# Attention kernel: ScalarE splits the next input at the head of a unit, VectorE makes the low part after its output or operand tile

## The chip, the cores and the metric

The kernel runs on one core of a Trainium2 chip. A core has TensorE (PE in the profile; its weight loads are PEld), VectorE (DVE), ScalarE (ACT), GpSimd (POOL) and SyncE (SP), which here issues every DMA. Each engine works through its own list of instructions in order and waits at semaphores for the others. The metric is the device time of one execution in microseconds. The kernel before took 4039.3 us as the median of three runs (4038.45 to 4039.53).

## The reference

The input `x` has shape (16, 512, 32, 32): 16 batches, 512 channels, 1024 positions. Cut to what matters:

```python
xr = x.reshape(B, C, S).transpose(0, 2, 1)
qkv = (xr @ w_qkv + b_qkv).reshape(B, S, 8, 3 * d_k)      # d_k = 64
q, k, v = jnp.split(qkv, 3, axis=-1)
attn = jnp.einsum('bihd,bjhd->bijh', q, k) * d_k ** -0.5
attn = jax.nn.softmax(attn, axis=2)
out = jnp.einsum('bijh,bjhd->bihd', attn, v).reshape(B, S, 512)
out = out @ w_proj + b_proj
return out.transpose(0, 2, 1).reshape(B, C, H, W) + x
```

## The kernel before, in words

Every fp32 operand of the large products is split into a high part, rounded to the matmul's type (`_h`), and a low part, the rest (`_l`). A product is then three matmuls: high by high, high by low, low by high.

A batch is 64 units, eight heads of eight units. `bodies` emits the units for batches 0 to 15 and a last round that only drains. In one unit PE does, in this order: four matmuls of transposed scores into the ring `st` (L471, L473); two of plain scores into `s1` (L419), from which DVE takes the row maxima for a head that comes later (`nm`, L658); half a *group* of six matmuls (12 of half the width for `v`) into the one bank `ps_g` (L397 or L413); in every fourth unit two that add up the probabilities (L518, L519); and the four matmuls of probabilities by values of the unit before, into `ps_o` (L531, L533). A unit with a group of six and no sums is 16 matmuls long, the commonest case.

A group takes two units and is one of three kinds by the table `GROUP`: `qk` (queries and keys of a later head), `v`, or `out` (the projection of the batch before). Before PE begins a group, it waits until the bank was emptied: after a `qk` group for `l_done` (DVE's `qk_l`, L636), after an `out` group for `out_ready` (DVE's `stage`, L734). The `qk` groups of units 50/51 and 52/53 belong to head 0 of the next batch (`head == HEADS`), and read the next input; the one that begins in unit 52 also waits for the last low part of it (`x_low`).

ACT makes four exponentials per unit (L592 to `p`, L595 to `p_h`), POOL the two low parts `p_l` (L760), DVE adds the probabilities to `acc` (L655) and takes the maxima. At a half's end (units 44 and 48 among others) ACT copies `acc` to `acc_h` (L611), and in the next unit half of `ps_o` to `tmp` (L584); DVE makes `acc_l` (L698) and adds the other half to `tmp` (L701). In units 3, 7, 19, 23, 35, 39 and so on, unit 51 with them, POOL multiplies `tmp` by `rinv` after its two low parts (`o`, L767).

The next input arrives in eight chunks c = 0 to 7, loaded to four ring buffers (L379; units 40 to 43 and 46 to 49). Chunk c is handled in unit 44 + c (`X_SPLIT`): ACT copies it to `x_h` (L550), then the low part `x_l` is a subtraction of two SBUF tiles, on POOL for c = 0, 1, 4, 5 (L744), on DVE for c = 2, 3, 6, 7, that is in units 46, 47, 50 and 51 (L721). The order of everything is written out by hand in each engine's `body`.

Of the kernel before, what the change touches and what calls it, by code (L numbers as in the profile page):

```python
# [5 lines left out]
def attention_kernel(nc, x, w_qkv, b_qkv, w_proj, b_proj, out):  # L6
    f32, f32r = mybir.dt.float32, mybir.dt.float32r
    ACT = mybir.ActivationFunctionType
    ALU = mybir.AluOpType
# [7 lines left out]
    KT = C // P  # L17
# [6 lines left out]
    XRING = 4  # L24
    CHUNKS = KT * NH
# [22 lines left out]
    X_SPLIT = {44 + c: c for c in range(CHUNKS)}  # L48
    X_LOAD = {c + (40 if c < XRING else 42): c for c in range(CHUNKS)}

    X_POOL = [c for c in range(CHUNKS) if c % KT < 2]
# [13 lines left out]
    def cols(n):  # L65
        return slice(n * HALF, (n + 1) * HALF)

    class Body:
# [9 lines left out]
        def at(self, per, i):  # L78
            return per * self.b + i if per * self.b + i > 0 else None
# [23 lines left out]
    with ctx:  # L103
# [18 lines left out]
        xs = [sb(f"x_{s}", [P, KT, S], f32r) for s in "hl"]  # L122
# [15 lines left out]
        ring = [sb(f"ring{i}", [P, HALF]) for i in range(XRING)]  # L138
# [42 lines left out]
        x_loaded = [sem(f"x_loaded{i}") for i in range(XRING)]  # L181
        x_high = sem("x_high")
        x_low = [sem(f"x_low{i}") for i in range(2)]
        qk_done = sem("qk_done")
# [354 lines left out]
        @block.scalar  # L539
        def _(act):  # L540
            def qk_high(head, n, bank):
                nc.scalar.activation(qk_h[:, cols(n)], bank[:], ACT.Identity,
                                     bias=bqk[:, head % HEADS:head % HEADS + 1], scale=1.0).then_inc(h_done, 1)

            def v_high(i, bank):
                nc.scalar.activation(v_place(i)[:, :, :, 0:D], bank[:].rearrange("p (j a d) -> p j a d", j=2, a=4),
                                     ACT.Copy).then_inc(vh_done, 1)

            def split_x(c, src):
                nc.scalar.activation(xs[0][:, c % KT, cols(c // KT)], src, ACT.Copy).then_inc(x_high, 1)  # L550

            for k in range(KT):
                act.wait_ge(w_loaded[k], 16)
                if k >= 2:
                    act.wait_ge(w_stored[k % 2], 16 * 4)
                for dst, src, scale in w_parts(k):
                    nc.scalar.activation(dst[0], src, ACT.Copy, scale=scale).then_inc(w_high, 1)
                for c in (k, k + KT):
                    act.wait_ge(x_staged[c], 16)
                    split_x(c, x_stage[c])  # L560
            act.wait_ge(wp_loaded, 16)
            for i in range(2):
                nc.scalar.activation(wp[0][:, 2 * i:2 * i + 2, :], wp_stage[:, 2 * i:2 * i + 2, :],
                                     ACT.Copy).then_inc(w_high, 1)
            act.wait_ge(bias_done, 1)
            for i in range(QK0):
                if i == 2:
                    for j in range(V0):
                        act.wait_ge(v_done, j + 1)
                        v_high(j, v_banks[j])  # L570
                    act.wait_ge(moved[0], 16 * MOVES)
                act.wait_ge(qk_done, i + 1)
                qk_high(i // 2, i % 2, qk_banks[i])

            def body(B):
                b, at = B.b, B.at
                for U in range(UNITS):
                    h, u = divmod(U, IT)
                    if U % 4 == 1 and B.on(half := (U - 5) // 4, HALVES):
                        rows, other = half_rows(half)  # L580
                        act.wait_ge(pv_done, at(UNITS, 4 * half + 4))
                        if (v := at(8, 2 * (half // 4) + half % 2 - 1)) is not None:
                            act.wait_ge(norm_done, v)
                        nc.scalar.copy(tmp[rows, half % 2, :], ps_o[other, :]).then_inc(half_moved, 1)  # L584
                    if B.now:
                        for e in range(2):
                            slot, to = B.slot(U, e), U % 2 * 2 + e
                            act.wait_ge(st_done, at(SLOTS, slot + 1))
                            if (v := at(2 * UNITS, 2 * (U - 2) + e + 1)) is not None:
                                act.wait_ge(acc_done, v)  # L590
                                act.wait_ge(pl_done, v)
                            nc.scalar.activation(p[:, to, :], st[slot % RING][:], ACT.Exp)  # L592
                            if e == 0 and (v := at(UNITS, U - 1)) is not None:
                                act.wait_ge(pv_done, v)
                            nc.scalar.activation(p_h[:, to, :], st[slot % RING][:], ACT.Exp).then_inc(st_free, 1)  # L595
                    kind, i, e = B.group(U)
                    if kind == "qk" and e == 1:
                        head, n = divmod(i, 2)
                        act.wait_ge(qk_done, at(16, i + 1))
                        if n == 0:  # L600
                            act.wait_ge(moved[(head - 1) % 2],
                                        at(16 * MOVES * HEADS // 2, 16 * MOVES * ((head - 1) // 2 + 1)))
                        qk_high(head, n, ps_g)
                    if kind == "v" and e == 1:
                        act.wait_ge(v_done, at(8, i + 1))
                        if (v := at(UNITS, (-16, 16, 48)[i // 4])) is not None:
                            act.wait_ge(pv_done, v)
                        v_high(i, ps_g)
                    if U % 4 == 0 and B.on(half := (U - 4) // 4, HALVES):
                        act.wait_ge(acc_done, at(2 * UNITS, 8 * half + 8))  # L610
                        nc.scalar.copy(acc_h[:], acc[:]).then_inc(acch_done, 1)  # L611
                    if U % 4 == 1 and B.on(half := (U - 5) // 4, HALVES):

                        slot, (rows, _) = B.sum_slot(half), half_rows(half)
                        row = slice(rows.start, rows.start + 1)
                        act.wait_ge(st_done, at(SLOTS, slot + 1))
                        nc.scalar.copy(rinv[row, half % 2, :], st[slot % RING][row, :]).then_inc(st_free, 1)
                    if U in X_SPLIT and B.ahead:
                        c = X_SPLIT[U]
                        i = c % XRING  # L620
                        act.wait_ge(x_loaded[i], at(16 * CHUNKS // XRING, 16 * (c // XRING + 1)))
                        act.wait_ge(qk_done, at(16, 15 + c // KT))
                        split_x(c, ring[i][:])
                    if U in OS_SPLIT and B.before:
                        n, k = OS_SPLIT[U]
                        act.wait_ge(norm_done, at(8, 2 * k + n + 1 - 8))
                        if (n, k) == (1, 0):
                            act.wait_ge(prod_done, at(8, KT - 8))
                        nc.scalar.copy(os_h[:, k, :], o[:, k, cols(n)]).then_inc(osh_done, 1)

            bodies(body)

        @block.vector
        def _(dve):
# [56 lines left out]
            def body(B):  # L691
                b, at = B.b, B.at
                for U in range(UNITS):
# [19 lines left out]
                    if U % 4 == 0 and B.on(half := (U - 8) // 4, HALVES):  # L713
                        n = half % 2
                        dve.wait_ge(s64_loaded[n], at(16 * HEADS, 16 * (half // 2 + 1)))
                        nc.vector.reciprocal(r64[n][:], s64[n][:]).then_inc(recip_done, 1)
                    if U in X_SPLIT and B.ahead and X_SPLIT[U] not in X_POOL:
                        c = X_SPLIT[U]
                        k, n = c % KT, c // KT
                        dve.wait_ge(x_high, at(CHUNKS, CHUNKS + c + 1))  # L720
                        nc.vector.tensor_tensor(xs[1][:, k, cols(n)], ring[c % XRING][:], xs[0][:, k, cols(n)].bitcast(f32),  # L721
                                                ALU.subtract).then_inc(x_low[1], 1)
                    kind, i, e = B.group(U)
                    if kind == "qk" and e == 1:
                        dve.wait_ge(h_done, at(16, i + 1))
# [4 lines left out]
                    if kind == "out" and e == 1:  # L730
                        g = i + 8
                        dve.wait_ge(prod_done, at(8, i + 1))
                        dve.wait_ge(res_loaded[g % 2], at(16 * KT, 16 * (g // 2 + 1) - 16 * KT))
                        nc.vector.scalar_tensor_tensor(out=stage[g % 2][:], in0=ps_g[:],  # L734
                                                       scalar=bp[:, g % KT:g % KT + 1], in1=stage[g % 2][:],
                                                       op0=ALU.add, op1=ALU.add).then_inc(out_ready, 1)

            bodies(body)

# [63 lines left out]
```

## Time and profile before

| What | Value |
|---|---|
| median of 3 runs | 4039.3 us (4038.45 to 4039.53) |
| the profiled execution | 4035.91 us, its span 4034.1 us |
| busy share of the span | PE 97%, weight loads 83%, DVE 82%, POOL 75%, ACT 73% |
| granted TensorE clock | 0.996 of full speed |
| instructions | 60038 |

The span runs from the first to the last instruction of the profiled execution. PE is busy nearly all of it, so time can only come from the stretches in which PE stands still, or go into new ones. The rows below name a start in us from the span's start, a duration in us, the engine, the line, output and inputs, and in square brackets the idle time of the engine before it with what ended it. The batch whose rows are shown is batch 7; its unit 48 begins at 1973.58, its unit 51 at 1986.01 and its unit 52 at 1989.67 (the first weight load of L471 in each).

### The profile page before, as it was taken

What the parts mean: (1) busy time and instruction counts of PE and PEld (TensorE: products, weight loads), DVE (VectorE), ACT (ScalarE), POOL (GpSimd) and SP (SyncE); (2) the same over time, 40 slices, a digit from 0 to 9 for tenths busy, and PEclk for the clock granted to TensorE, in tenths of its full rate; (3) what the DMA queues carried; (4) which work ended last, traced back from release to release, by engine and by line L of the source; (5) the groups of instructions that cost most, each with busy time, mean ns of one, the idle gap of its engine ahead of it and who ended that gap; (6) DMA issues with size and microseconds to landing.
All of it is one profiled execution on the core that took longest, in us unless ns stands there. A gap on an engine that the chain in (4) does not pass through costs nothing.

```text
span 4034.1 us, 60038 instructions
## 1 busy us (share of the span) xinstructions
PE 3933.0 (97%) x18464; PEld 3355.3 (83%) x18464; DVE 3309.2 (82%) x4442; ACT 2934.7 (73%) x5527; POOL 3008.7 (75%) x2376
## 2 busy tenths in 40 slices
PE   4999999999999999999999999999999999999997
PEld 3878888888888888888888888888888888888885
DVE  3888888888888888888888888888888888888884
ACT  2777777777777777777777777777777777777774
POOL 1787777787777877777777777877778777777775
PEclk9999999999999999999999999999999999999999
DMA  6343443444334444443444434443344444434432
GB/s 185 86 121 106 120 110 106 112 117 127 102 102 114 111 125 115 117 105 100 130 108 118 112 105 112 118 129 100 101 116 111 125 114 113 108 99 130 109 86 71
DMA packets 263375, 453.33 MB, mean 112 GB/s; under 512 B 107920, under 2 KB 118160, under 8 KB 258960
## 3 DMA queue, kind: packets, MB, share of 16 engines
q1 hardware_dynamic: 263056, 449.48, 42.1%
q8 instruction: 150, 2.46, 0.3%
q14 instruction: 169, 1.38, 0.1%
HBM read 206.58 MB, written 41.42 MB: 61 GB/s over the span
## 4 chain that ended last, share of the span: by engine, by line
PE 88%; issue 4%; DVE 3%; ACT 3%; POOL 1%; SPq 1%; DMA 1%; ACTq 0%; POOLq 0%; DVEq 0%
PE ps_g L397 24%; PE s L419 10%; PE ps_o L533 10%; PE ps_o L531 10%; PE st L473 10%; PE st L471 10%; PE ps_g L413 9%; DVE acc L655 2%; PE st L518 1%; PE st L519 1%; ACT p_hl L595 1%; ACT x_h L550 1%; ACT p L592 1%; POOL p_hl L760 1%; DVE stage L734 0%
## 5 line engine op out<-in xcount | busy, mean ns | idle before, releaser
L760 POOL TENSOR_TENSOR p_hl<-p,p_hl 128x512 fp32r<-128x512 f32 x2048 | 2603.7, 1292 | 934.5 <-ACT p_hl L595 933.6
L592 ACT ACTIVATE p<-st 128x512 f32<-128x512 f32 x2048 | 1232.5, 602 | 711.5 <-PE st L473 700.1
L658 DVE TENSOR_REDUCE nm<-s 128x1 fp32r<-128x1024 f32 x1024 | 1250.6, 1221 | 370.2 <-PE s L419 359.3
L655 DVE TENSOR_TENSOR acc<-acc,p 128x512 f32<-128x512 f32 x1792 | 1236.3, 690 | 26.2 <-ACT p_hl L595 0.5
L595 ACT ACTIVATE p_hl<-st 128x512 fp32r<-128x512 f32 x2048 | 1240.8, 606 | 0.0
L531 PE MATMUL ps_o<-p_hl,v_hl 128*128 128x512 f32 x2048 | 801.5, 391 | 4.3 <-POOL p_hl L760 3.6
L473 PE MATMUL st<-q,k 128*128 128x512 f32 x2048 | 803.4, 392 | 0.0
L533 PE MATMUL ps_o<-p_hl,v_hl 128*128 128x512 f32 x2048 | 800.4, 391 | 0.0
L471 PE MATMUL st<-q,k 128*128 128x512 f32 x2048 | 798.3, 390 | 0.4 <-DMA q<-max_d 0.4
L397 PE MATMUL ps_g<-x_h,wq 128*128 128x512 f32 x2016 | 711.6, 393 | 6.6 <-DVE qk_l L636 6.6
L419 PE MATMUL s<-k,q 128*128 128x512 f32 x2048 | 646.4, 396 | 9.4 <-DVE nm L658 9.4
L419 PEld LDWEIGHTS s<-k,q 128*128 128x128 f32 x2048 | 554.9, 309 | 53.8 <-DVE nm L658 13.3
L531 PEld LDWEIGHTS ps_o<-p_hl,v_hl 128*128 128x128 f32 x2048 | 385.2, 188 | 89.0 <-POOL p_hl L760 12.2
L471 PEld LDWEIGHTS st<-q,k 128*128 128x128 f32 x2048 | 384.6, 188 | 83.3 <-issue 1.1
L473 PEld LDWEIGHTS st<-q,k 128*128 128x128 f32 x2048 | 384.8, 188 | 81.1
L397 PEld LDWEIGHTS ps_g<-x_h,wq 128*128 128x128 f32 x2016 | 378.3, 188 | 83.5 <-DVE qk_l L636 11.3
L533 PEld LDWEIGHTS ps_o<-p_hl,v_hl 128*128 128x128 f32 x2048 | 385.3, 188 | 74.4
L413 PE MATMUL ps_g<-wv,x_h 128*128 128x256 f32 x2016 | 404.7, 283 | 0.0
L397 PE MATMUL ps_g<-x_l,wq 128*128 128x512 f32 x1008 | 398.4, 395 | 0.0
L397 PE MATMUL ps_g<-os_hl,wp_h 128*128 128x512 f32 x1024 | 327.3, 401 | 24.9 <-POOL os_hl L776 13.6
L413 PEld LDWEIGHTS ps_g<-wv,x_h 128*128 128x128 f32 x2016 | 332.5, 192 | 0.1
L611 ACT CAST acc_h<-acc 128x512 fp32r<-128x512 f32 x256 | 150.5, 588 | 210.1 <-DVE acc L655 210.1
(78 smaller groups left out, 3699.5 us busy)
## 6 DMA issues: line engine op xcount, KB each, us to landing
wq<-wq_d SPq DMA_DIRECT2D x128, 512.0 KB, 4.5
k<-qk_h SPq DMA_DIRECT2D x256, 256.0 KB, 4.2
wv<-wv_d SPq DMA_DIRECT2D x32, 1024.0 KB, 5.5
q<-qk_h SPq DMA_DIRECT2D x128, 256.0 KB, 3.8
q<-qk_l SPq DMA_DIRECT2D x128, 256.0 KB, 4.9
k<-qk_l SPq DMA_DIRECT2D x128, 256.0 KB, 5.1
q<-q SPq DMA_DIRECT2D x256, 128.0 KB, 4.9
rinv<-rinv_d SPq DMA_DIRECT2D x256, 128.0 KB, 2.8
```

The lines of the kernel that those rows point to most:

```text
L397: mm = nc.tensor.matmul(bank[:], left(i, k), right(j, k), start=e == 0, stop=e == NT - 1)
L413: mm = nc.tensor.matmul(bank[:, tile * 4 * D:(tile + 1) * 4 * D], xs[j][:, k, at:at + P], wv[:, i, k, :], start=e == 0, stop=e == NT - 1)
L419: mm = nc.tensor.matmul(s1[:, cols(n)], q1[head % 2][:, it // 4 * HALF + it % 4:(it // 4 + 1) * HALF:4], k1[head % 2][:, cols(n)], start=T ...
L471: nc.tensor.matmul(st[slot % RING][:], k1[i][:, keys], q1[i][:, cols(n)], start=True, stop=False)
L473: nc.tensor.matmul(st[slot % RING][:], k2[i][:, keys], q2[:, cols(n)], start=False, stop=True).then_inc(st_done, 1)
L531: nc.tensor.matmul(ps_o[:], values, p_h[:, slot, :], start=pair == 0 and e == 0, stop=False)
L533: mm = nc.tensor.matmul(ps_o[:], values, p_l[:, slot, :], start=False, stop=pair == 3 and e == 1)
L592: nc.scalar.activation(p[:, to, :], st[slot % RING][:], ACT.Exp)
L595: nc.scalar.activation(p_h[:, to, :], st[slot % RING][:], ACT.Exp).then_inc(st_free, 1)
L655: nc.vector.tensor_tensor(acc[:], acc[:], probs, ALU.add).then_inc(acc_done, 1)
L658: nc.vector.tensor_reduce(nm[:, it:it + 1], s1[:], AXX, ALU.max, negate=True).then_inc(max_done, 1)
L760: nc.gpsimd.tensor_tensor(p_l[:, to, :], p[:, to, :], p_h[:, to, :].bitcast(f32), ALU.subtract).then_inc(pl_done, 1)
```

## The change

In the units that handle a chunk of the next input, ACT's wait for the load and its copy to `x_h` stand ahead of the four exponentials instead of behind all else in the unit (in units 45 and 49 behind the copy to `tmp`). DVE's `x_l` stands behind the unit's `qk_l`, `v` low part or `stage`, instead of ahead of it. The orders of PE, POOL and SP are the same row for row.

```diff
                         nc.scalar.copy(tmp[rows, half % 2, :], ps_o[other, :]).then_inc(half_moved, 1)
+                    if U in X_SPLIT and B.ahead:
+                        c = X_SPLIT[U]
+                        i = c % XRING
+                        act.wait_ge(x_loaded[i], at(16 * CHUNKS // XRING, 16 * (c // XRING + 1)))
+                        act.wait_ge(qk_done, at(16, 15 + c // KT))
+                        split_x(c, ring[i][:])
                     if B.now:
...
                         nc.scalar.copy(rinv[row, half % 2, :], st[slot % RING][row, :]).then_inc(st_free, 1)
-                    if U in X_SPLIT and B.ahead:
-                        c = X_SPLIT[U]
-                        i = c % XRING
-                        act.wait_ge(x_loaded[i], at(16 * CHUNKS // XRING, 16 * (c // XRING + 1)))
-                        act.wait_ge(qk_done, at(16, 15 + c // KT))
-                        split_x(c, ring[i][:])
...
                         nc.vector.reciprocal(r64[n][:], s64[n][:]).then_inc(recip_done, 1)
-                    if U in X_SPLIT and B.ahead and X_SPLIT[U] not in X_POOL:
-                        c = X_SPLIT[U]
-                        k, n = c % KT, c // KT
-                        dve.wait_ge(x_high, at(CHUNKS, CHUNKS + c + 1))
-                        nc.vector.tensor_tensor(xs[1][:, k, cols(n)], ring[c % XRING][:], xs[0][:, k, cols(n)].bitcast(f32),
-                                                ALU.subtract).then_inc(x_low[1], 1)
                     kind, i, e = B.group(U)
...
                                                        op0=ALU.add, op1=ALU.add).then_inc(out_ready, 1)
+                    if U in X_SPLIT and B.ahead and X_SPLIT[U] not in X_POOL:
+                        c = X_SPLIT[U]
+                        k, n = c % KT, c // KT
+                        dve.wait_ge(x_high, at(CHUNKS, CHUNKS + c + 1))
+                        nc.vector.tensor_tensor(xs[1][:, k, cols(n)], ring[c % XRING][:], xs[0][:, k, cols(n)].bitcast(f32),
+                                                ALU.subtract).then_inc(x_low[1], 1)
```

DVE before, units 46 and 47 of batch 1 (each unit is an add, a maximum, an add; `ring3` holds chunk 3, `stage0` the output tile):

```order
458 L655 TENSOR_TENSOR acc<-acc,p 128x512
459 L721 TENSOR_TENSOR x_l<-ring2,x_h 128x512
460 L655 TENSOR_TENSOR acc<-acc,p 128x512
461 L658 TENSOR_REDUCE nm<-s1 128x1
462 L655 TENSOR_TENSOR acc<-acc,p 128x512
463 L721 TENSOR_TENSOR x_l<-ring3,x_h 128x512
464 L734 SCALAR_TENSOR_TENSOR stage0<-ps_g,bp,stage0 128x512
465 L655 TENSOR_TENSOR acc<-acc,p 128x512
```

The same place of the changed kernel:

```order
458 L655 TENSOR_TENSOR acc<-acc,p 128x512
459 L735 TENSOR_TENSOR x_l<-ring2,x_h 128x512
460 L655 TENSOR_TENSOR acc<-acc,p 128x512
461 L658 TENSOR_REDUCE nm<-s1 128x1
462 L655 TENSOR_TENSOR acc<-acc,p 128x512
463 L728 SCALAR_TENSOR_TENSOR stage0<-ps_g,bp,stage0 128x512
464 L735 TENSOR_TENSOR x_l<-ring3,x_h 128x512
465 L655 TENSOR_TENSOR acc<-acc,p 128x512
```

In unit 46 nothing moved, since no tile is due there; in unit 47 `stage` went ahead of `x_l`.

DVE before, unit 51, the second place, with the last chunk and the operand tile `qk_l`:

```order
480 L658 TENSOR_REDUCE nm<-s1 128x1
481 L655 TENSOR_TENSOR acc<-acc,p 128x512
482 L721 TENSOR_TENSOR x_l<-ring3,x_h 128x512
483 L636 SCALAR_TENSOR_TENSOR qk_l<-ps_g,bqk,qk_h 128x512
484 L655 TENSOR_TENSOR acc<-acc,p 128x512
```

The same place of the changed kernel:

```order
480 L658 TENSOR_REDUCE nm<-s1 128x1
481 L655 TENSOR_TENSOR acc<-acc,p 128x512
482 L636 SCALAR_TENSOR_TENSOR qk_l<-ps_g,bqk,qk_h 128x512
483 L735 TENSOR_TENSOR x_l<-ring3,x_h 128x512
484 L655 TENSOR_TENSOR acc<-acc,p 128x512
```

Here `x_l` of chunk 7 comes after `qk_l`; unit 50 has no tile and stays as it was.

ACT before, from the end of unit 44 to the first exponential of unit 46 (the half's end and the chunks 0 and 1):

```order
599 L595 ACTIVATE p_hl<-st1 128x512
600 L611 CAST acc_h<-acc 128x512
601 L550 ACTIVATE x_h<-ring0 128x512
602 L584 COPY tmp<-ps_o 64x512
603 L592 ACTIVATE p<-st2 128x512
604 L595 ACTIVATE p_hl<-st2 128x512
605 L592 ACTIVATE p<-st0 128x512
606 L595 ACTIVATE p_hl<-st0 128x512
607 L542 ACTIVATE qk_h<-ps_g,bqk 128x512
608 L617 COPY rinv<-st1 1x512
609 L550 ACTIVATE x_h<-ring1 128x512
610 L592 ACTIVATE p<-st2 128x512
```

The same place of the changed kernel:

```order
600 L601 ACTIVATE p_hl<-st1 128x512
601 L617 CAST acc_h<-acc 128x512
602 L584 COPY tmp<-ps_o 64x512
603 L550 ACTIVATE x_h<-ring1 128x512
604 L598 ACTIVATE p<-st2 128x512
605 L601 ACTIVATE p_hl<-st2 128x512
606 L598 ACTIVATE p<-st0 128x512
607 L601 ACTIVATE p_hl<-st0 128x512
608 L542 ACTIVATE qk_h<-ps_g,bqk 128x512
609 L623 COPY rinv<-st1 1x512
610 L550 ACTIVATE x_h<-ring2 128x512
611 L598 ACTIVATE p<-st2 128x512
```

The number of copies between two sets of exponentials is the same as before; each place now holds the chunk that followed, and `tmp` comes directly behind `acc_h`.

## Rows read from the trace of the kernel before

**Rows 1.** The page's part 1: busy time and share of the span

```profile
PE 3933.0 (97%) x18464; PEld 3355.3 (83%) x18464; DVE 3309.2 (82%) x4442; ACT 2934.7 (73%) x5527; POOL 3008.7 (75%) x2376
```

**Rows 2.** Waits of the whole span: who for whom, us, times, longest

```profile
PEld ps_g L397 <- DVE stage L734: 22.4, 34, 1.4
PEld ps_g L397 <- DVE qk_l L636: 13.6, 29, 1.0
```

**Rows 3.** Timeline of PE's weight loads, batch 7, units 46 to 52

```profile
1967.73 0.30 PEld L397 LDWEIGHTS ps_g<-os_hl,wp_h 128*128 128x128 f32 x2 [0.17 <-DVE qk_l L636]
...
1973.58 0.19 PEld L471 LDWEIGHTS st<-q,k 128*128 128x128 f32 x1
...
1975.77 0.30 PEld L397 LDWEIGHTS ps_g<-os_hl,wp_h 128*128 128x128 f32 x2 [0.74 <-DVE stage L734]
...
1983.82 0.19 PEld L397 LDWEIGHTS ps_g<-x_h,wq 128*128 128x128 f32 x1 [0.30 <-DVE stage L734]
...
1986.01 0.19 PEld L471 LDWEIGHTS st<-q,k 128*128 128x128 f32 x1
...
1989.67 0.19 PEld L471 LDWEIGHTS st<-q,k 128*128 128x128 f32 x1
...
1991.85 0.19 PEld L397 LDWEIGHTS ps_g<-x_h,wq 128*128 128x128 f32 x1 [0.73 <-DVE qk_l L636]
```

**Rows 4.** Timeline of DVE in the same units

```profile
1963.75 0.69 DVE L701 TENSOR_TENSOR tmp<-ps_o,tmp 64x512 f32<-64x512 f32 x1 [0.44 <-ACT tmp L584]
...
1970.28 1.79 DVE L721 TENSOR_TENSOR x_l<-ring,x_h 128x512 fp32r<-128x512 f32 x1 [0.26 <-ACT x_h L550]
...
1974.31 0.74 DVE L721 TENSOR_TENSOR x_l<-ring,x_h 128x512 fp32r<-128x512 f32 x1
1974.98 0.74 DVE L734 SCALAR_TENSOR_TENSOR stage<-ps_g,bp,stage 128x512 f32<-128x512 f32 x1
...
1986.01 1.83 DVE L721 TENSOR_TENSOR x_l<-ring,x_h 128x512 fp32r<-128x512 f32 x1
...
1990.43 0.71 DVE L721 TENSOR_TENSOR x_l<-ring,x_h 128x512 fp32r<-128x512 f32 x1 [0.24 <-ACT x_h L550]
1991.06 0.74 DVE L636 SCALAR_TENSOR_TENSOR qk_l<-ps_g,bqk,qk_h 128x512 fp32r<-128x512 f32 x1
```

**Rows 5.** Timeline of POOL in the same units (x2: two instructions)

```profile
1968.97 2.55 POOL L760 TENSOR_TENSOR p_hl<-p,p_hl 128x512 fp32r<-128x512 f32 x2
...
1984.75 2.54 POOL L760 TENSOR_TENSOR p_hl<-p,p_hl 128x512 fp32r<-128x512 f32 x2
1988.05 2.54 POOL L760 TENSOR_TENSOR p_hl<-p,p_hl 128x512 fp32r<-128x512 f32 x2 [0.75 <-ACT p_hl L595]
1990.54 1.74 POOL L767 TENSOR_TENSOR o<-tmp,rinv 128x512 f32<-128x512 f32 x1
```

**Rows 6.** Unit 35, weight load: the unit's begin

```profile
1924.42 0.19 PEld L471 LDWEIGHTS st<-q,k 128*128 128x128 f32 x1
```

**Rows 7.** Unit 35, DVE: qk_l and the instruction behind it

```profile
1928.33 0.75 DVE L636 SCALAR_TENSOR_TENSOR qk_l<-ps_g,bqk,qk_h 128x512 fp32r<-128x512 f32 x1 [0.28 <-ACT qk_h L542]
1929.00 0.69 DVE L655 TENSOR_TENSOR acc<-acc,p 128x512 f32<-128x512 f32 x1
```

**Rows 8.** Unit 35, POOL: its multiplication by rinv

```profile
1928.97 1.29 POOL L767 TENSOR_TENSOR o<-tmp,rinv 128x512 f32<-128x512 f32 x1
```

**Rows 9.** Timeline of ACT, units 48 and 51

```profile
1974.45 0.60 ACT L592 ACTIVATE p<-st 128x512 f32<-128x512 f32 x1 [1.09 <-PE st L473]
...
1989.19 0.69 ACT L542 ACTIVATE qk_h<-ps_g,bqk 128x512 fp32r<-128x512 f32 x1 [0.24 <-PE ps_g L397]
```

**Rows 10.** SP's load of chunk 6, issued in unit 48 of batch 7

```profile
1976.01 0.59 SPq L379 DMA_DIRECT2D ring<-x_in  x1
```

**Rows 11.** Line L379 over the span: issue to landing

```profile
DMA to landing us min/median/max: 3.0/3.8/6.7
```

**Rows 12.** Timeline of DVE, batch 0, unit 47

```profile
256.02 1.77 DVE L721 TENSOR_TENSOR x_l<-ring,x_h 128x512 fp32r<-128x512 f32 x1 [0.26 <-ACT x_h L550]
```

**Rows 13.** Line L721 over the span

```profile
L721 DVE TENSOR_TENSOR x_l<-ring,x_h x60: 690/892/1837, 256.0 to 3705.6; 128x512 fp32r<-128x512 f32 x60
```

## The prediction

> **What bounds the kernel now.** I read the busy shares first: PE is busy 97% of the span, every other engine 82% or less [rows 1]. So the question is only where PE stands still. The waits of the whole span come next: the two that concern this change are weight loads of a group that wait for DVE, 22.4 us for `stage` and 13.6 us for `qk_l` [rows 2]. Then the timeline of one batch shows where. A unit without a wait is 3.66 us long (1986.01 to 1989.67), and PE's weight loads stand still at four places of a batch: 0.17 us in unit 46 for `qk_l`, 0.74 in unit 48 and 0.30 in unit 50 for `stage`, 0.73 in unit 52 for `qk_l` [rows 3]. About 0.04 us stands before any load, so the four cost 0.13 + 0.70 + 0.26 + 0.69 = 1.78 us. All four lie where chunks of the next input are handled. In batches 1 to 14 the pattern repeats, 14 x 1.78 = 25 us; batch 15 has no next input; batch 0 has no `out` groups and is taken apart below. So 25 us, 0.6%, is nearly all that an order of these units can give.
>
> Why DVE is late there is in its own timeline. `x_l` takes 0.71 to 1.83 us [rows 4, 13]. The long ones are stopped by POOL: `x_l` at 1970.28 ends at 1972.07, POOL's instruction that ran beside it ends at 1971.52; `x_l` at 1986.01 ends at 1987.84, POOL's at 1987.29 [rows 4, 5]. Both times DVE is done 0.55 us after POOL's instruction ends: it waits for that end. At 1990.43 DVE was waiting when POOL's pair ended (1988.05 + 2.54 = 1990.59); now `x_l` ended at 1991.14, again 0.55 later, and POOL's L767 was the one held: 1.74 us against 1.29 in unit 35 [rows 4, 5, 8]. So who is first matters, and a loser waits for a whole instruction of the other.
>
> **The change, part by part.** No instruction is added or removed; each copy and each subtraction keeps its duration, except for such collisions.
>
> ACT: each place between two sets of exponentials holds as many copies as before, so the exponentials stand where they stood. The copy of chunk 0 goes ahead of unit 44's set and that of chunk 4 ahead of unit 48's; ACT was idle 1.09 us there in unit 48 [rows 9], more than the 0.65 us of a copy, so nothing is late. Were there no such idle time it would be 0.65 us on the exponentials and POOL behind them. Two things get better. `tmp` follows `acc_h` directly in units 45 and 49, and DVE's 0.44 us wait for it goes [rows 4]. And `x_h` is there a unit earlier, so DVE's 0.26 us wait goes too, and its `x_l` of chunk 2 is asked for earlier, in the first of POOL's two `p_l` instead of the second: it then waits for the first's end, runs 0.55 us and beats the second, about 1 us instead of 1.79.
>
> The wait for the load moves a unit ahead as well. Behind it stand all exponentials. The nearest case is chunk 6: issued at 1976.01 with 3.8 us to landing [rows 10, 11], so there at 1979.8; ACT wants it at the head of unit 50, behind `rinv`, about 1981.7 after the shift. That leaves 1.9 us, and with the longest landing of the run (6.7) it is 1 us late, now and then. I take nothing, at the worst 1 us in each of 14 batches.
>
> Unit 46: `qk_l` comes up to 0.44 us earlier, the wait of 0.13 goes. Unit 48: `stage` takes the place of `x_l`, starting at 1974.31 at the latest and ending at 1975.05, when PE's load begins to wait at 1975.77 - 0.74 = 1975.03; with the shorter collision before it DVE comes still earlier. The 0.70 goes. Unit 50: the half's end moves with PE, and the 0.44 us is more than the 0.26; the wait goes. Bounds for these three together: 0 (all stays) and 1.09 us (all goes). I take 1.09, since each has a margin in its rows.
>
> Unit 52: this is the part that I doubt. Its group needs `qk_l` and the last `x_l`, both from DVE in unit 51. Before, `x_l` ran first, while DVE waited for nothing else, and `qk_l` ended both. Now `x_l` starts behind `qk_l`, and `qk_l` has to wait for ACT's `qk_h`, which waits for PE [rows 9]. Unit 35 shows the same stretch without an `x_l`: the unit begins at 1924.42, `qk_l` starts 3.91 us into it, DVE's next instruction 4.58, and POOL's L767 4.55 [rows 6, 7, 8]. Unit 51 has the same L767 and, once DVE is no longer late, the same times. So `x_l` will start 0.03 us behind L767. If POOL is first, `x_l` ends at 4.55 + 1.29 + 0.55 = 6.39 us into unit 51, and the weight load follows 0.05 us later at 6.44. The load begins to wait at 3.66 + (1991.85 - 0.73 - 1989.67 = 1.45) = 5.11. The wait is 1.33 us and costs 1.29. If DVE is first, `x_l` ends 0.55 us after POOL's pair, at about 4.59 + 0.55 = 5.14: a wait of 0.08, a cost of 0.04.
>
> Which? At 1986.01 POOL's second `p_l` began at nearly the same time as `x_l` (half of the pair's 2.54 us after 1984.75), and POOL was first [rows 4, 5]. At 1990.43 L767 started 0.11 us later than `x_l`, and DVE was first. Here POOL starts 0.03 us ahead; so POOL, unless its own chain in unit 51 is later than in unit 35 by some 0.05 to 0.15 us. It may be: in unit 50 DVE's `x_l` of chunk 6 now gets in between two `p_l` and holds the second for 0.45 us (1.74 - 1.29), which by my chain leaves POOL free in unit 51 only just in time. The nearest rows say POOL, and I take 1.29.
>
> The Trainium skill, SBUF — State Buffer, section "SBUF: two separate sides", says that a VectorE operation with two SBUF inputs and a GpSimd operation share one port pair as a lock, and that whichever starts first keeps it for its whole instruction. By that rule L767, 0.03 us ahead, holds `x_l`, and the sum is the one that I take; the trace agrees as far as the 0.55 us goes, though its starts are not sharp enough to call a tie.
>
> **The sum.** Per batch 1.78 falls to 1.29, 0.49 us; times 14 is 6.9 us. Batch 0 runs these units bound by DVE; its `x_l` took 1.77 us at 256.02 [rows 12], which falls to some 0.6 from where POOL ends; with one 0.44 us and the same end in unit 52 I put it at 2 us (bounds 0 and 4). Together 8.9 us. The profiled execution took 4035.9 us, so 4027.0; the median of the runs stands 3.4 us above it, so 4030.4.
>
> **The rivals.** (B) DVE is first in unit 51: per batch 1.78 falls to 0.04, 14 x 1.74 = 24.4, with batch 0 26.4 us, 4012.9. For it: POOL may be late by the little that it needs. Against: unit 35's 0.03 us and the tie at 1986.01. Some batches may go one way and some the other, anywhere between.
> (C) The gains of units 46 to 50 don't come, because DVE is held by another full `p_l` in unit 46 or the copies at the head make POOL late, while unit 52 keeps its 0.7: no change, 4039 (4036 to 4041). For it: three small moves must all come true. Against: each has a margin.
> (D) Slower: in unit 51 `x_l` loses to L767 and again to the `p_l` right behind it (POOL works back to back there). It decides if POOL keeps its claim when DVE is already waiting. The price is one more POOL instruction, 14 x 1.29 = 18 us, less 8.9: 4048. Against: in all 60 `x_l` none is longer than 1.84 us [rows 13], that is, none was held for two. A load of chunk 6 that is late by 1 us in every batch would give 4039 + 5 and belongs to this side too.
>
> **How the numbers follow.** My sum has a chance of 0.55, B with the mixed cases 0.22, C 0.13, D and its like 0.10. A change under 0.2%, 8.1 us, can't be told from none in a measurement of this kernel. My sum, 8.9 us, stands close to it, with 4026 to 4034 as its own range, so 0.34 of the 0.55 counts as faster and 0.21 as no change; B is faster throughout; C is no change but for 0.02 slower. Faster 0.56, same 0.32, slower 0.12. The range runs from B to just past no change, 4012 to 4040; all but D and a little beyond B lies in it.
>
> **What would show it.** Right: no wait of weight loads for `stage` in units 48 and 50 and none in unit 46; one wait of about 1.3 us in unit 52 that ends with `x_l`; `x_l` of unit 51 1.8 us long behind a L767 of 1.3; `x_l` of units 46 and 50 about 1 us; DVE's wait for `tmp` gone. Wrong by B: `x_l` of 0.7 us in unit 51 and L767 of 1.7. Wrong by C: the wait for `stage` in unit 48 still near 0.7. Wrong by D: `x_l` of 3 us, or ACT idle before `x_h` until a load lands.

## The result and the profile after

The changed kernel takes 4030.1 us (median of 17 runs, 4028.4 to 4033.0) against 4038.6 us of the kernel before (17 runs on the same chip). The ratio is 0.9978, with a 95% interval of 0.9972 to 0.9985: 8.5 us faster. The interval doesn't contain a ratio of 1, but it reaches below the 0.2% that the prediction took as the least that can be told. The prediction was 4030.4 and a gain of 8.9 us.

The profiled executions differ by less, 4034.1 against 4030.6 us of span, since the start before the first unit took 87.4 us in the one and 91.1 in the other, and units 0 to 43 of batch 0 took 156.7 and 158.0. Unit for unit the trace is sharper. The table gives, as a mean over batches 1 to 14, by how much a unit of 3.67 us was longer (from its first weight load to that of the next), and the time of units 44 to 53 in all. Everything between those units, up to unit 44 of batch 15, took 3077.6 us in both. (Units 45, 49 and 53 hold two matmuls more and were 0.45 us longer in both.)

| | unit 46 | unit 48 | unit 50 | unit 52 | units 44 to 53, batches 1 to 14 | batch 0 |
|---|---|---|---|---|---|---|
| before | 0.13 | 0.70 | 0.27 | 0.72 | 558.1 | 38.8 |
| after | 0 | 0 | 0 | 1.34 | 551.1 | 37.1 |

So 7.0 us come from the 14 batches and 1.6 from batch 0, 8.6 in all. Three of four waits went, and the fourth nearly doubled.

The busy shares of the page after, which answer to [rows 1]:

```profile
PE 3925.7 (97%) x18464; PEld 3358.9 (83%) x18464; DVE 3306.8 (82%) x4442; ACT 2935.0 (73%) x5527; POOL 3024.0 (75%) x2376
```

PE is busy 7 us less, because its recorded busy time covers a part of a wait: before, 0.43 us of the 0.70 of unit 48 were recorded as idle, and nothing of the 0.13 of unit 46. POOL is busy 15 us more, 13 of them because 46 of its instructions were held by DVE instead of 18, each for some 0.46 us. PE's two waits for DVE of [rows 2] have become these, over the whole span (who waited for whom, us, times, longest):

```profile
PEld ps_g L397 <- issue: 34.8, 17, 8.2
...
PE ps_g L397 <- DVE x_l L735: 16.2, 15, 1.1
...
PEld ps_g L397 <- DVE stage L728: 8.1, 6, 1.5
```

There is no wait for `qk_l` any more. The 34 waits for `stage` are six, those of the last round. The 15 for `x_l` are new, one in each batch that has a next input. The weight load that stood in front of each is put down to "issue" (17 times; the other two, 14.4 us, stand in the last round and stood there before), and the matmul behind it names `x_l`. In batch 7, whose unit 51 begins at 1985.20 and unit 52 at 1988.87, the weight load of unit 52 reads:

```profile
1991.69 0.19 PEld L397 LDWEIGHTS ps_g<-x_h,wq 128*128 128x128 f32 x1 [1.38 <-issue]
```

This answers to the wait of 0.73 us in [rows 3]. DVE's timeline of the same batch answers to [rows 4]:

```profile
1963.65 0.69 DVE L701 TENSOR_TENSOR tmp<-ps_o,tmp 64x512 f32<-64x512 f32 x1
...
1970.04 0.94 DVE L735 TENSOR_TENSOR x_l<-ring,x_h 128x512 fp32r<-128x512 f32 x1
...
1973.63 0.74 DVE L728 SCALAR_TENSOR_TENSOR stage<-ps_g,bp,stage 128x512 f32<-128x512 f32 x1
1974.29 0.94 DVE L735 TENSOR_TENSOR x_l<-ring,x_h 128x512 fp32r<-128x512 f32 x1
...
1985.16 0.95 DVE L735 TENSOR_TENSOR x_l<-ring,x_h 128x512 fp32r<-128x512 f32 x1
...
1989.11 0.75 DVE L636 SCALAR_TENSOR_TENSOR qk_l<-ps_g,bqk,qk_h 128x512 fp32r<-128x512 f32 x1 [0.28 <-ACT qk_h L542]
1989.78 1.80 DVE L735 TENSOR_TENSOR x_l<-ring,x_h 128x512 fp32r<-128x512 f32 x1
```

The 0.44 us wait for `tmp` is gone. Three of the four `x_l` of the batch take 0.94 us, where before two took 1.8 and two 0.7. `stage` is done at 1974.37, 0.6 us into unit 48. The last `x_l`, behind `qk_l`, takes 1.80 us. POOL beside it answers to [rows 5]:

```profile
1969.13 3.00 POOL L760 TENSOR_TENSOR p_hl<-p,p_hl 128x512 fp32r<-128x512 f32 x2
...
1984.25 5.54 POOL L760 TENSOR_TENSOR p_hl<-p,p_hl 128x512 fp32r<-128x512 f32 x4
1989.74 1.29 POOL L767 TENSOR_TENSOR o<-tmp,rinv 128x512 f32<-128x512 f32 x1
```

L767 starts 0.04 us ahead of `x_l` and is not held (1.29 us). `x_l` ends at 1991.58, 0.55 us after it. All 14 batches from 1 to 14 show this order and an `x_l` of 1.80 us. In batch 0 POOL was late: `x_l` waited for a `p_l`, took 1.32 us and was ahead of L767.

### The profile page after: what moved, and what is told of

The parts are those of the page before. It is cut to its first block, busy times and chain, and to the rows that moved or that the text cites. A ratio compares the mean times of both kernels' runs of the same rounds, so it can differ in the third digit from the quotient of the medians.

```text
span 4030.6 us, 60038 instructions
## 1 busy us (share of the span) xinstructions
PE 3925.7 (97%) x18464; PEld 3358.9 (83%) x18464; DVE 3306.8 (82%) x4442; ACT 2935.0 (73%) x5527; POOL 3024.0 (75%) x2376
## 4 chain that ended last, share of the span: by engine, by line
PE 94%; DVE 2%; issue 1%; ACT 1%; POOL 1%; SPq 1%; DMA 1%; POOLq 0%; DVEq 0%; ACTq 0%
PE ps_g L397 26%; PE s L419 11%; PE st L473 11%; PE ps_o L533 11%; PE ps_o L531 11%; PE st L471 11%; PE ps_g L413 9%; PE st L518 1%; PE st L519 1%; DVE acc L655 1%; DVE x_l L735 1%; POOL p_hl L760 1%; SPq L272 0%; ACT p_hl L601 0%; ACT qk_h L542 0%
```

## The experiments

Each was timed in five rounds against the kernel before on the same chip: the first four on one chip (before: 4038.3 us), the last two on another (before: 4038.1 us), so gains over before are compared, not times. This is what the traces show in the same units, with each ratio and its 95% interval:

| | median us | ratio to before | unit 46 | unit 48 | unit 50 | unit 52 | batches 1 to 14 | batch 0 |
|---|---|---|---|---|---|---|---|---|
| ACT's part alone | 4029.9 | 0.9979 (0.9971 to 0.9988) | 0 | 0.69 | 0 | 0.71 | 552.0 | 36.1 |
| DVE's part alone | 4045.8 | 1.0018 (1.0009 to 1.0026) | 0.14 | 0.03 | 0.85 | 1.34 | 565.7 | 38.2 |
| chunk 7 ahead of `qk_l` | 4021.2 | 0.9955 (0.9942 to 0.9969) | 0 | 0 | 0 | 0.69 | 542.0 | 36.3 |
| POOL waits for chunk 7 | 4013.8 | 0.9939 (0.9926 to 0.9951) | 0 | 0 | 0 | 0.23 | 535.6 | 36.7 |
| chunk 7 behind the maximum | 4011.0 | 0.9934 (0.9921 to 0.9946) | 0 | 0 | 0 | 0.05 | 532.9 | 36.7 |
| chunk 7 alone moved | 4046.4 | 1.0022 (1.0012 to 1.0031) | 0.13 | 0.71 | 0.26 | 1.34 | 566.6 | 38.2 |

**ACT's part alone.** The kernel before with the first of the two moves:

```diff
                         nc.scalar.copy(tmp[rows, half % 2, :], ps_o[other, :]).then_inc(half_moved, 1)
+                    if U in X_SPLIT and B.ahead:
...
+                        split_x(c, ring[i][:])
                     if B.now:
```

> The kernel before with ACT's part alone: the copies to x_h at the head, DVE's x_l still ahead of qk_l and stage. Theory (DVE and POOL take turns at a lock; DVE's lateness makes PE wait): the waits of units 46 and 50 go, since tmp follows acc_h directly. In unit 47 x_l of chunk 3 is asked for just after POOL's second p_l began and waits for its end, stage comes behind it, so unit 48 keeps a wait of 0.70 us. In unit 52 x_l goes ahead of qk_l, waits for POOL's pair, qk_l ends about 0.7 us late. So 1.4 us of waits per batch instead of 1.8: about 6 us faster in 14 batches, with batch 0 some 8 us, near 4031. Rival (the gain of the change comes from stage ahead of x_l alone, ACT's order is worth nothing): within 2 us of before, 4039.

Measured: 8.4 us faster than before, as much as the whole change. The waits of units 46 and 50 went, which the rival excludes. Those of units 48 and 52 stayed. Unit 47 in DVE's timeline, POOL beside it and the weight load of unit 48 (batch 7):

```profile
1969.30 1.60 DVE L721 TENSOR_TENSOR x_l<-ring,x_h 128x512 fp32r<-128x512 f32 x1
1970.82 0.74 DVE L734 SCALAR_TENSOR_TENSOR stage<-ps_g,bp,stage 128x512 f32<-128x512 f32 x1
```

```profile
1966.06 4.29 POOL L760 TENSOR_TENSOR p_hl<-p,p_hl 128x512 fp32r<-128x512 f32 x3
```

```profile
1971.61 0.30 PEld L397 LDWEIGHTS ps_g<-os_hl,wp_h 128*128 128x128 f32 x2 [0.73 <-DVE stage L734]
```

An earlier DVE only meets POOL's `p_l` there: `x_l` takes 1.60 us instead of 0.74 [rows 4], and what was gained in unit 46 is given back before `stage`. So DVE's move, on top of ACT's, is worth nothing (8.5 against 8.4 us): it takes 0.69 us out of unit 48 and puts 0.63 into unit 52.

**DVE's part alone.** The kernel before with the second move:

```diff
                                                        op0=ALU.add, op1=ALU.add).then_inc(out_ready, 1)
+                    if U in X_SPLIT and B.ahead and X_SPLIT[U] not in X_POOL:
...
+                                                ALU.subtract).then_inc(x_low[1], 1)
```

> The kernel before with DVE's part alone: x_l behind qk_l and stage, ACT's copies still at the unit's end. Theory: stage of unit 47 is in time but for 0.07 us; DVE however stays as late as before at the half's end, while PE comes there 0.6 us sooner, so the wait turns up in unit 50 instead (about 0.9 us for stage), and unit 52 waits 1.3 us for x_l behind L767. Per batch 0.1 + 0.1 + 0.9 + 1.3 = 2.4 us against 1.8: about 8 us slower, 4047. Rival (the two parts are worth what they are worth apart, stage ahead of x_l takes away the 0.7 of unit 48): as fast as the whole change or nearly, 4031.

Measured: 7.5 us slower than before. `stage` ahead of `x_l` does take away the wait of unit 48, and then 0.85 us stand in unit 50, where 0.27 stood. DVE's timeline in unit 49 has the wait for `tmp` still in it, in front of the `stage` that is late:

```profile
1983.22 0.69 DVE L701 TENSOR_TENSOR tmp<-ps_o,tmp 64x512 f32<-64x512 f32 x1 [0.44 <-ACT tmp L584]
...
1986.41 0.74 DVE L728 SCALAR_TENSOR_TENSOR stage<-ps_g,bp,stage 128x512 f32<-128x512 f32 x1
```

The parts are not worth apart what they are worth together: the time changes by -8.4 and +7.5 us apart, by -8.5 together. The rival's sum of parts is refuted.

**Chunk 7 ahead of `qk_l`.** The changed kernel, with `x_l` of chunk 7 back in its old place:

```diff
+                    if U in X_SPLIT and B.ahead and X_SPLIT[U] == 7:
...
                     kind, i, e = B.group(U)
...
-                    if U in X_SPLIT and B.ahead and X_SPLIT[U] not in X_POOL:
+                    if U in X_SPLIT and B.ahead and X_SPLIT[U] in (2, 3, 6):
```

> The changed kernel, but x_l of chunk 7 (unit 51) ahead of qk_l as before. Theory: it is asked for while POOL's second p_l runs, waits for its end and runs 0.55 us, qk_l follows, and unit 52 waits about 0.7 us for qk_l instead of 1.3 for x_l: 0.6 us in each of 14 batches, 8 to 9 us faster than the change, near 4021. Rival (unit 52 waits for something that is the same in both orders, as the sum of DVE's work in unit 51): the time of the changed kernel, 4030.

Measured: 17.2 us faster than before, 8.7 more than the change. The wait of unit 52 is 0.69 and for `qk_l` again, so it isn't the same in both orders. In unit 51 of batch 7 DVE and POOL read, and then the weight load of unit 52:

```profile
1985.66 1.59 DVE L721 TENSOR_TENSOR x_l<-ring,x_h 128x512 fp32r<-128x512 f32 x1
1987.17 0.74 DVE L636 SCALAR_TENSOR_TENSOR qk_l<-ps_g,bqk,qk_h 128x512 fp32r<-128x512 f32 x1
```

```profile
1982.41 4.30 POOL L766 TENSOR_TENSOR p_hl<-p,p_hl 128x512 fp32r<-128x512 f32 x3
1986.66 1.73 POOL L773 TENSOR_TENSOR o<-tmp,rinv 128x512 f32<-128x512 f32 x1
```

```profile
1987.96 0.19 PEld L397 LDWEIGHTS ps_g<-x_h,wq 128*128 128x128 f32 x1 [0.73 <-DVE qk_l L636]
```

POOL's last `p_l` ends at 1986.71 and `x_l` at 1987.25, 0.54 us later. Here the multiplication by `rinv` (now L773) is the one that is held, 1.73 us.

**POOL waits for chunk 7.** The changed kernel with one wait:

```diff
+                        if U == 51 and B.ahead:
+                            pool.wait_ge(x_low[1], at(KT, 2 * KT))
                         nc.gpsimd.tensor_tensor(o[:, pair % KT, cols(n)], tmp[:, n, :], rinv[:, n, :],
```

> The changed kernel with one wait more: in unit 51 POOL waits for x_l of chunk 7 before its multiplication L767, so that this can't be first. Theory (x_l of 1.8 us is held by L767): x_l ends 0.55 us after POOL's second p_l, is 0.65 to 0.8 us long, the wait of unit 52 falls from 1.3 to under 0.1 us: 14 x 1.3 = 18 us faster than the change, near 4012. Rival (x_l is long for another reason, as DMA traffic or its place behind qk_l): x_l stays 1.8 us, the time stays at 4030 or grows with the late L767.

Measured: 24.5 us faster than before, 16.0 more than the change. The order of DVE is that of the changed kernel, only POOL's multiplication, L769 here, is kept out of the way. DVE, then POOL:

```profile
1978.72 0.75 DVE L636 SCALAR_TENSOR_TENSOR qk_l<-ps_g,bqk,qk_h 128x512 fp32r<-128x512 f32 x1 [0.28 <-ACT qk_h L542]
1979.39 0.68 DVE L735 TENSOR_TENSOR x_l<-ring,x_h 128x512 fp32r<-128x512 f32 x1
```

```profile
1975.11 4.28 POOL L760 TENSOR_TENSOR p_hl<-p,p_hl 128x512 fp32r<-128x512 f32 x3
1980.24 1.30 POOL L769 TENSOR_TENSOR o<-tmp,rinv 128x512 f32<-128x512 f32 x1 [0.85 <-DVE x_l L735]
```

`x_l` falls from 1.80 to 0.68 us. That the multiplication held it is shown by this: nothing else was changed. The wait of unit 52 is 0.23 us and not under 0.1: `x_l` starts 0.67 us after `qk_l` and needs 0.68 even with POOL idle. The kernel is faster although POOL stands idle for 0.85 us before L769.

**Chunk 7 behind the maximum.** The changed kernel, with that `x_l` two places earlier than in the kernel before:

```diff
                         maximum(it)
+                    if U in X_SPLIT and B.ahead and X_SPLIT[U] == 7:
...
                     if B.on(unit := U - 1, UNITS):
                         add_probs(B, unit, 1)
...
-                    if U in X_SPLIT and B.ahead and X_SPLIT[U] not in X_POOL:
+                    if U in X_SPLIT and B.ahead and X_SPLIT[U] in (2, 3, 6):
```

> The changed kernel, with x_l of chunk 7 two places earlier than in the kernel before: in unit 51 behind the maximum, ahead of the second add. Theory: x_h of chunk 7 is there since unit 50, thanks to ACT's order. x_l is asked for while POOL's first p_l of the unit runs, waits for its end some 0.4 us, runs 0.55 us and holds the second p_l; the second add and qk_l follow, qk_l 0.5 us later than without x_l. PE's wait in unit 52 falls from 1.3 to about 0.1 us, for qk_l: 17 us faster than the change, near 4013. Rival (what e4 gained came from the late L767 as such, which leaves POOL free for something else): L767 is in its old place here, so the time stays above 4020.

Measured: 27.1 us faster than before, the fastest of all by the median. Its interval overlaps that of the fourth experiment, but the trace has 2.7 us less in the 14 batches (532.9 against 535.6). L773 is in its old place and the rival's time is missed by 9 us. DVE in unit 51, then POOL:

```profile
1975.91 0.94 DVE L715 TENSOR_TENSOR x_l<-ring,x_h 128x512 fp32r<-128x512 f32 x1
1976.77 0.69 DVE L655 TENSOR_TENSOR acc<-acc,p 128x512 f32<-128x512 f32 x1
1977.37 0.73 DVE L636 SCALAR_TENSOR_TENSOR qk_l<-ps_g,bqk,qk_h 128x512 fp32r<-128x512 f32 x1
```

```profile
1973.28 4.72 POOL L766 TENSOR_TENSOR p_hl<-p,p_hl 128x512 fp32r<-128x512 f32 x3
1977.97 1.29 POOL L773 TENSOR_TENSOR o<-tmp,rinv 128x512 f32<-128x512 f32 x1
```

`x_l` meets a `p_l` that has 0.4 us to go and is 0.94 us long; the `p_l` behind it is held, 4.72 us for the three, but nothing waits for that. `qk_l` then starts without waiting for ACT, and unit 52 waits 0.05 us. Of the 25 us that stood in these units, next to nothing is left. The place rests on ACT's move: `x_l` starts 2.94 us into unit 51 here, and before, `x_h` of chunk 7 was done 4.4 us into it; with ACT's move it is done 0.1 us into it.

**Chunk 7 alone moved.** The kernel before with one instruction per batch moved behind `qk_l`:

```diff
-                    if U in X_SPLIT and B.ahead and X_SPLIT[U] not in X_POOL:
+                    if U in X_SPLIT and B.ahead and X_SPLIT[U] in (2, 3, 6):
...
                                                        op0=ALU.add, op1=ALU.add).then_inc(out_ready, 1)
+                    if U in X_SPLIT and B.ahead and X_SPLIT[U] == 7:
```

> The kernel before with one instruction moved per batch: x_l of chunk 7 (unit 51) behind qk_l; ACT's order and the other chunks as before. Theory: x_l starts 0.1 to 0.2 us behind L767, is held for the whole of it (1.8 us long), unit 52 waits 1.3 us for x_l instead of 0.7 for qk_l: 14 x 0.6 = 8 us slower, 4047. That is the loss inside the change by itself. Rival (it is only a loss once DVE is early, as in the changed kernel, since a late DVE meets POOL elsewhere): within 2 us of before.

Measured: 8.3 us slower than before, all of it in unit 52, 1.34 instead of 0.72 us in 14 batches. DVE is later here than in the changed kernel and starts `x_l` 0.22 us behind L773 (in batch 7) instead of 0.04, which saves nothing, since the end of POOL's instruction decides:

```profile
1996.46 1.62 DVE L741 TENSOR_TENSOR x_l<-ring,x_h 128x512 fp32r<-128x512 f32 x1
```

```profile
1996.24 1.29 POOL L773 TENSOR_TENSOR o<-tmp,rinv 128x512 f32<-128x512 f32 x1
```

The rival is refuted: the loss doesn't need an early DVE.

## Why the prediction was right, step by step

- **The waits of units 46, 48 and 50.** Forecast to go, 1.09 us per batch; they went, 1.10. For all three both parts were needed: ACT's takes the waits of 46 and 50 away by itself; DVE's takes that of 48 away, but without ACT's it only turns up in 50. No run tells apart ACT's two effects, the earlier `tmp` and the earlier `x_h`.
- **`x_l` of chunk 2 about 1 us instead of 1.79.** It is 0.94. The step named the first `p_l` as the one that it waits for, and POOL's second then held: POOL's pair in unit 46 takes 3.0 us instead of 2.55.
- **Unit 52.** The doubtful step. The sum took 1.29 us, from an L767 that starts 0.03 us ahead. Measured are 1.34 us and 0.04. `x_l` starts 4.58 us into the unit, as in unit 35, and the weight load follows its end by 0.11 us, where the sum took 0.05. POOL's chain was late by almost nothing in unit 51, so L767 was ahead in each of the 14 batches.
- **The copies at the head cost nothing.** So it was for the exponentials: in the units of the chunks the first of each starts within 0.06 us of its old place. A load was late once in the run, by 0.8 us, for chunk 6 in batch 0; the step had said "now and then" and took nothing.
- **Batch 0.** Taken at 2 us, measured 1.6. The forecast's "same end in unit 52" did not hold: POOL was late there, and `x_l` was ahead of L767, yet unit 52 waited 0.1 us longer than before. The `x_l` of chunk 6, behind the late load, took 1.82 us instead of 0.80, a collision that the forecast had not.
- **The total.** It comes closer than its terms: the gain is 0.4 us too high and the time before, taken from three runs, 0.7 above the median of 17, and the two errors work against each other.
- **The rivals.** B, DVE first in unit 51, is what the fourth experiment made by force: 24.5 us faster against a forecast of 26.4. Its cost in unit 52 was sized at 0.04 and is 0.23, for that sum let `x_l` end 0.55 us behind POOL's pair, 5.14 us into the unit, although it doesn't start before `qk_l` is through: 4.58 + 0.68 = 5.26, and 0.11 to the weight load. C and D did not happen; no `x_l` in any of the runs was held for more than one instruction of POOL.

The sum is right for its reasons, but by luck of a narrow place: L767 starts 0.04 us ahead, in no trace was POOL first with a start more than 0.01 us behind that of `x_l`, and who is first is worth 16 us here. A POOL about 0.1 us later in unit 51 would have brought rival B; the forecast had no row to exclude that and said so. What was missed is that a version three times as good lay one move away. The doubtful step said that `x_l` and `qk_l` compete for unit 52, and that `x_h` is there a unit earlier. Put together, they ask for the last `x_l` ahead of `qk_l` (17.2 us faster than before), and best ahead of the second add too, where a `p_l` is about to end (27.1).

## What to carry to other kernels

When two engines take turns, as DVE and POOL do here, an operation costs what the other engine is in the middle of when it is asked for; place it by the other's timeline, where an instruction of the other is about to end, and not by the order of its own list alone. What PE waits for is a set: moving one member behind another helps only until the moved one becomes the last. And two moves that each look like a gain have to be timed together and apart: here the first by itself gave all that both gave.

## What the runs showed of the hardware

- A `tensor_tensor` of DVE with both inputs in SBUF (128x512 fp32) takes 0.68 us when POOL is idle (fourth experiment). Behind a `tensor_tensor` of POOL it ends 0.54 to 0.56 us after that one's end (401 of the 480 `x_l` of the eight traces), and reads for instance 0.94, 1.60 or 1.80 us by when it was asked for.
- The Trainium skill, SBUF — State Buffer, section "SBUF: two separate sides", says that the one that starts first keeps the shared ports. The traces agree and add who is next: when DVE was already waiting as POOL went from one instruction to its next (L766 to L773 in the third experiment), DVE was first, and POOL's instruction became 1.71 to 1.77 us long instead of 1.29. No `x_l` was held for two. When DVE's start was recorded 0.04 us after POOL's, POOL was first.
- Recorded starts don't show a close order. POOL was first with a start up to 0.01 us behind that of `x_l` (kernel before), and DVE was first from 0.085 us on (first experiment); no trace has a case between.
- The recorded length of a held instruction contains its wait, so busy time grows where nothing more is done: POOL's in the changed kernel by 13 us from held instructions alone.
